# One block for mixing and experts, half of the receptance moved behind the experts, and recurrence weights loaded earlier, in a four-layer sequence model

### Which function is being tuned?

```python
# layer 1; shift_state is cond_1024
xprev = jnp.concatenate([shift_state[:, None, :], x[:, :-1]], axis=1)
dxprev = xprev - x
xk = x + dxprev * time_maa_k
xr = x + dxprev * time_maa_r
e_idx = token_ids.reshape(N).astype(jnp.int32) * HASH_PRIME % E
...
buf = jnp.zeros((E * C + 1, D), dtype=x.dtype).at[slot].set(xk_flat)
expert_in = buf[:E * C].reshape(E, C, D)
h = jnp.square(jax.nn.relu(jnp.einsum('ecd,edf->ecf', expert_in, w_key)))
expert_out = jnp.einsum('ecf,efd->ecd', h, w_value)
...
y = out_pad[slot].reshape(B, T, D)
r = jax.nn.sigmoid(jnp.einsum('btd,ed->bte', xr, w_recept))
return r * y
# and x = x + layer(x) for each of the four layers
```

### Which lines change?

The block that mixes and the block of the experts become one, with the loop over the two chunks unrolled. The receptance of the first chunk is made there, and the second chunk's xk is turned into rows in the middle of it; the receptance of the second chunk moves to `combine`, in halves before the transposes of either chunk. The first load of the experts' rows waits on the scatters themselves. The squared hidden rows overwrite the relu's tile, and the tiles of mixing and of the experts share one piece of memory. The weights of the recurrences are loaded behind the last uses of the experts' buffers, no longer in `combine`. The eight opening matmuls of a recurrence stage become 128 columns wide where they were 512.

```diff
 def recurrences(...):
...
             for n in range(8):
-                last = pe.matmul(k.banks[n][:, :], warm[:, 0:P], warm[:, :], start=True, stop=True)
+                last = pe.matmul(k.banks[n][:, 0:P], warm[:, 0:P], warm[:, 0:P], start=True, stop=True)
...
 def experts(nc, k, dram, m, recept, xr, wr):
...
             @block.sync
             def _(sp):
+                sp.dma_start(maa[:], dram["maa"]).then_inc(maa_in, 16)
+                sp.dma_start(wr[:], dram["w_recept"]).then_inc(recept_in, 16)
+                for s in range(2):
+                    sp.dma_start(key[s][:], dram["w_key"][s]).then_inc(key_in[s], 16)
+                    sp.dma_start(val[s][:], dram["w_value"][s]).then_inc(val_in[s], 16)
...
+                def load_gate(to, name, g):
+                    sp.dma_start(to[:, g], dram[name][g]).then_inc(k.gru_in, 16)
+
+                sp.wait_ge(xr_mixed, CM)
+                sp.wait_ge(k.scattered, 16 * TPC * CM * (m + 1))
                 load_x(0, 0)
                 load_x(1, 1)
...
                 next_val(less * 2, 0)
                 next_val(less * 2 + 1, 1)

+                sp.wait_ge(key_ps, less * (2 * FH) + 3 * FH)
+                load_leaky(sp, k, dram)
+                sp.wait_ge(key_ps, less * (2 * FH) + 4 * FH)
+                load_gate(k.ug, "ug", 0)
+                load_gate(k.ug, "ug", 1)
+                sp.wait_ge(val_ps, less * 2 + 5)
+                load_gate(k.ug, "ug", 2)
+                load_gate(k.wg, "wg", 0)
+                sp.wait_ge(val_ps, less * 2 + 6)
+                load_gate(k.wg, "wg", 1)
+                load_gate(k.wg, "wg", 2)
             @block.tensor
             def _(pe):
+                def rows_of(c):
+                    pe.wait_ge(mixed, c + 1)
+                    for n in range(TPC):
+                        if c > 0:
+                            pe.wait_ge(rows_ready, (c - 1) * TPC + n + 1)
+                        for o in range(KC):
+                            last = pe.transpose(k.banks[n][:, o * P:(o + 1) * P], xk[:, o, n // TH, (n % TH) * P:(n % TH + 1) * P], k.ident[:])
+                        last.then_inc(rows_t, 1)
+
+                rows_of(0)
+                pe.wait_ge(recept_in, 16)
+                pe.wait_ge(xr_mixed, 1)
+                for o in range(KC):
+                    if o == KC // 2:
+                        rows_of(1)
+                    receptance(pe, k.banks[4 + o], wr, xr[0], o).then_inc(r_ps, 1)
...
+            @block.scalar
+                def rows_of(c):
+                    if c > 0:
+                        act.wait_ge(rows_free, c)
+                    for n in range(TPC):
+                        act.wait_ge(rows_t, c * TPC + n + 1)
+                        act.activation(rows[:, n, :], k.banks[n][:, :], ACT.Copy).then_inc(rows_ready, 1)
...
 def combine(nc, k, dram, m, recept, xr, wr):
...
-        @block.sync
-        def _(sp):
-            load_leaky(sp, k, dram)
-            load_gru(sp, k, dram)
...
                     if i > 0:
                         dve.wait_ge(added, done - TPC)
+                        dve.wait_ge(r_ready, KC)
...
             for i in range(CM):
+                for o in range(i * (KC // CM), (i + 1) * (KC // CM)):
+                    receptance(pe, k.banks[4 + o], wr, xr[1], o).then_inc(r_ps, 1)
                 for n in range(TPC):
                     pe.wait_ge(k.gathered[i][n], 16 * m + 16)
+                    if i > 0:
+                        pe.wait_ge(r_ready, n + 1)
...
+        @block.scalar
+        def _(act):
+            for o in range(KC):
+                act.wait_ge(r_ps, o + 1)
+                act.activation(recept[1][:, o].rearrange("p t b -> p (t b)"), k.banks[4 + o][:, :], ACT.Sigmoid).then_inc(r_ready, 1)
...
+def receptance(pe, bank, wr, x, o):
+    for q in range(KC):
+        last = pe.matmul(bank[:, :], wr[:, q, o, :], x[:, q, :], start=(q == 0), stop=(q == KC - 1))
+    return last
```

More of the change, by code:

```diff
@@ L82, in load_leaky @@
     sp.dma_start(k.alpha[:], dram["alpha"]).then_inc(k.leaky_in, 16)
[L85 to L90, removed]
 def wait_alone(k, engine, sem, value):
@@ L834, in recurrences, with experts @@
     clear_semaphores(nc, sems + with_l * [k.leaky_in] + with_g * [k.gru_in])
-def experts(nc, k, dram, m, recept):
+def experts(nc, k, dram, m, recept, xr, wr):
     tag = k.next_run()
@@ L848, in experts, with piece @@
         maa = sb("maa", [P, 2, KC])
+        put = [[sb(f"put{c}_{n}", [P, 1], I32) for n in range(TPC)] for c in range(CM)]
+        shared = sb("shared", [P, 3 * KC * TOKC])
+        taken = 0
+        def piece(pattern, **axes):
+            nonlocal taken
+            size = 1
+            for n in axes.values():
+                size *= n
+            taken += size
+            return shared[:, taken - size:taken].rearrange(pattern, **axes)
+        dx = piece("p (t c b) -> p t c b", t=TC, c=KC, b=B)
+        xk = piece("p (c b t) -> p c b t", c=KC, b=B, t=TC)
+        rows = piece("p (n d) -> p n d", n=TPC, d=D)
+        taken = 0
+        xin = [piece("p (g c) -> p g c", g=NGT, c=P) for _ in range(2)]
+        xt = [piece("p (g q r) -> p g q r", g=NGT, q=KC, r=32) for _ in range(2)]
+        rel = [piece("p (h t) -> p h t", h=FH, t=NGT * P) for _ in range(2)]
+        hid = [piece("p (h g q r) -> p h g q r", h=FH, g=NGT, q=KC, r=32) for _ in range(2)]
+        yo = [piece("p (g c) -> p g c", g=NGT, c=P) for _ in range(2)]
         key, val = k.key, k.val
@@ L942, in experts @@
-        with ExitStack() as c2:
[L943 to L949, removed]
+        with ExitStack() as c2:
             x_in = [sem(f"m_x_in{s}") for s in range(2)]
@@ L1001, in _ @@
                 next_val(less * 2 + 1, 1)
+                sp.wait_ge(key_ps, less * (2 * FH) + 3 * FH)
[9 more added lines that the diff above has]
+                load_gate(k.wg, "wg", 2)
             @block.tensor
             def _(pe):
+                def rows_of(c):
[13 more added lines that the diff above has]
+                    receptance(pe, k.banks[4 + o], wr, xr[0], o).then_inc(r_ps, 1)
                 less = pairs_less_two(pe)
+                pe.wait_ge(rows_ready, CM * TPC)
                 def keys(item, s, loads):
@@ L1022, in values @@
                     pe.wait_ge(val_in[s], loads)
-                    pe.wait_ge(hid_ready, item * FH + FH)
+                    pe.wait_ge(hid_ready, item * FH + 3 * FH)
                     pe.wait_ge(yo_ready, item + 1)
@@ L1034, in _ @@
                 keys(0, 0, 16)
+                pe.wait_ge(r_ready, KC)
                 with pe.Fori(0, less + 1) as i:
@@ L1042, in _ @@
                 values(less * 2 + 3, 1, less * 16 + 32)
+            @block.gpsimd
+            def _(pool):
+                for c in range(CM):
+                    pool.wait_ge(idx_ready, c + 1)
+                    for n in range(TPC):
+                        wait_alone(k, pool, rows_ready, c * TPC + n + 1)
+                        pool.indirect_dma_start(out=dram["expert_in"][:, :], out_offset=bass.IndirectOffsetOnAxis(ap=put[c][n][:, 0:1], axis=0),
+                                                in_=rows[:, n, :], in_offset=None).then_inc(k.scattered, 16)
+                    wait_alone(k, pool, k.scattered, 16 * TPC * (m * CM + c + 1))
+                    pool.sem_inc(rows_free, 1)
             @block.scalar
             def _(act):
+                def rows_of(c):
+                    if c > 0:
+                        act.wait_ge(rows_free, c)
+                    for n in range(TPC):
+                        act.wait_ge(rows_t, c * TPC + n + 1)
+                        act.activation(rows[:, n, :], k.banks[n][:, :], ACT.Copy).then_inc(rows_ready, 1)
+                rows_of(0)
+                for o in range(KC):
+                    if o == KC // 2:
+                        rows_of(1)
+                    act.wait_ge(r_ps, o + 1)
+                    act.activation(recept[0][:, o].rearrange("p t b -> p (t b)"), k.banks[4 + o][:, :], ACT.Sigmoid).then_inc(r_ready, 1)
                 less = pairs_less_two(act)
@@ L1050, in relu @@
                         act.wait_ge(key_ps, item * FH + h + 1)
-                        act.wait_ge(sq_made, item * FH + h + 1)
+                        act.wait_ge(hid_ready, item * FH + h + 1)
                         act.activation(rel[s][:, h], k.banks[2 * s + h][:, 0:NGT * P], ACT.Relu).then_inc(rel_ready, 1)
@@ L1075, in _ @@
             def _(dve):
+                dve.sem_inc(hid_ready, 2 * FH)
+                dve.sem_inc(rel_ready, 2 * FH)
+                dve.sem_inc(yo_ready, 2)
+                dve.sem_inc(val_ps, 2)
+                for s in range(2):
+                    dve.sem_inc(y_out[s], 64)
+                dve.wait_ge(maa_in, 16)
+                for c in range(CM):
+                    n0 = (m * CM + c) * TH
+                    now = chunk_steps(k.A, m * CM + c)
```

(55 more changed lines are left out.)

### Where does the old version spend its time?

One profiled execution on the slowest core, in us unless ns is written; L12 is line 12 of the kernel. 1 busy time (PEld: TensorE's weight loads), 2 busy tenths in 40 slices (PEclk: granted clock), 3 DMA queues, 4 the chain that ended last, 5 costly groups with the idle time before them and its releaser, 6 DMA issues. The chain is left out here.

```text
span 10409.3 us, 670809 instructions
## 1 busy us (share of the span) xinstructions
PE 9814.8 (94%) x306953; PEld 8533.1 (82%) x306959; DVE 5486.5 (53%) x28385; ACT 3067.8 (29%) x16155; POOL 341.9 (3%) x999
## 2 busy tenths in 40 slices
PE   6888789999999889999999889999999889999999
PEld 4555589999999789999999779999999767777776
DVE  3444346666666346666666346666666245444543
ACT  2333213333333223333333123333333112222221
POOL 0000000000000000000000000000000000000000
PEclk9999999999999999999999999999999989999999
DMA  2101350000000430000000620000000710000000
GB/s 94 37 28 37 148 199 5 5 5 5 5 5 5 189 151 5 5 5 5 5 5 5 242 98 5 5 5 5 5 5 5 289 55 7 7 7 8 7 7 14
DMA packets 107584, 448.70 MB, mean 43 GB/s; under 512 B 14977, under 2 KB 64129, under 8 KB 79714
## 3 DMA queue, kind: packets, MB, share of 16 engines
q1 hardware_dynamic: 71138, 379.08, 9.4%
q10 hardware_dynamic: 28672, 12.60, 0.4%
q0 software_dynamic: 5120, 16.78, 0.4%
HBM read 360.11 MB, written 48.30 MB: 39 GB/s over the span
## 5 line engine op out<-in xcount | busy, mean ns | idle before, releaser
L165 PE MATMUL bank<-weights,h_gru 128*2 128x128 f32 x131072 | 4073.7, 274 | 73.1 <-DVE h_gru L814 39.1
L165 PEld LDWEIGHTS bank<-weights,h_gru 128*2 128x2 f32 x131072 | 3487.6, 110 | 571.1 <-DVE h_gru L814 523.5
L165 PE MATMUL bank<-weights,h_leaky 128*2 128x128 f32 (+1 forms) x65536 | 2273.5, 273 | 190.0 <-ACT h_leaky L693 181.7
L165 PE MATMUL bank<-weights,rh_run 128*2 128x128 f32 (+1 forms) x65536 | 2248.6, 273 | 3.9 <-issue 2.2
L165 PEld LDWEIGHTS bank<-weights,h_leaky 128*2 128x2 f32 (+1 forms) x65536 | 1820.0, 97 | 512.2 <-ACT h_leaky L693 468.3
L165 PEld LDWEIGHTS bank<-weights,rh_run 128*2 128x2 f32 (+1 forms) x65536 | 1772.4, 97 | 136.1 <-DVE rh_run L795 104.6
L792 DVE STREAM_TRANSPOSE r_t_run<-bank 128x64 f32<-128x64 f32 x4096 | 779.9, 229 | 954.5 <-PE bank L165 941.6
L677 ACT ACTIVATE cand_and_keep_run<-h_t_run 128x4 f32<-128x4 f32 x4096 | 696.8, 209 | 1567.0 <-DVE h_t_run L811 1566.8
L811 DVE STREAM_TRANSPOSE h_t_run<-bank 128x64 f32<-128x64 f32 x4096 | 780.7, 229 | 652.7 <-PE bank L165 652.6
L667 ACT ACTIVATE gate_r_run<-r_t_run 128x4 f32<-128x4 f32 x4096 | 690.6, 206 | 1239.9 <-DVE r_t_run L792 1223.0
L822 DVE STREAM_TRANSPOSE l_t_run<-bank 128x128 f32<-128x128 f32 (+1 forms) x2560 | 682.0, 282 | 547.5 <-PE bank L165 486.5
(11 more groups left out here) (159 smaller groups left out, 4524.5 us busy)
## 6 DMA issues: line engine op xcount, KB each, us to landing
weights<-in_w_key SPq DMA_DIRECT2D x64, 2048.0 KB, 13.2
weights<-in_w_value SPq DMA_DIRECT2D x64, 2048.0 KB, 14.2
ada_w_run<-in_w SPq DMA_DIRECT2D x16, 1024.0 KB
xin_run<-expert_in SPq DMA_DIRECT2D x256, 48.0 KB, 11.0
expert_out<-yo_run ACTq DMA_DIRECT2D x256, 48.0 KB, 7.4
weights<-in_wg SPq DMA_DIRECT2D x12, 1024.0 KB, 16.3
weights<-in_ug SPq DMA_DIRECT2D x12, 1024.0 KB, 22.4
expert_in<-zeros_run SPq DMA_DIRECT2D x16, 576.0 KB
```

The costliest lines, as they stand in the source:

```text
L165: last = pe.matmul(bank[32 * j:32 * j + m, 0:P], states[:, q - chunks.start, :], w[:, q, j * P:(j + 1) * P], start=False, stop=(q == KC - ...
```

### How fast was the old version?

| | |
|---|---|
| median of three runs | 10390.25 us (10390.05 to 10396.76) |
| profiled execution, its own time | 10411.07 us |
| profiled execution, span | 10409.3 us |
| TensorE matmul busy | 9814.8 us (94%) |
| VectorE busy | 5486.5 us (53%) |
| ScalarE busy | 3067.8 us (29%) |
| GpSimd busy | 341.9 us (3%) |
| mean granted TensorE clock | 0.985 of full speed |
| last mixture stage: mixing, 8099 to 8146 us | 47 us |
| its experts, 8151 to 8342 us | 191 us, DMA share 0.89, 339 GB/s |
| its combine, 8348 to 8375 us | 27 us, DMA share 0.94, granted clock 0.50 |

### What was predicted before the run?

The prediction took the four mixture stages, in series between the recurrences, to set the time: mixing -39, gathering +8, weight waits -6, opening matmuls -8, sum -45 us, giving 10345 us, range 10325 to 10368.

### Faster or slower?

New time over old: 1.0123, so slower.

The changed kernel takes 10518.4 us (median of five, 10480.1 to 10547.9), the kernel before 10390.3 us (10387.4 to 10396.8). The ratio is 1.0123, 95% interval 1.0102 to 1.0144: about 128 us slower, and scattered over 68 us where the kernel before scatters over 9. The profiled execution is the fastest of the five, 10480.1 us; that of the kernel before, 10411.1 us, lies 21 us above its median. So the profiles show 69 of the 128 us.

What follows compares the result with a forecast made beforehand.

Steps and rivals of the forecast that it cites:

- Everything behind it shifts with it: Mixture stages: the first expert load goes out about 9.8 us earlier, and all work after it moves earlier equally.
- Mixing: Four mixture stages: first expert load waits only for the scatter, going out about 9.8 us earlier each; -39 us.
- Gathering: First gather to last addition: takes the moved 14 us of receptance, TensorE decides; about 2 us longer each, +8 us.
- the rival on record: Gathering: slow TensorE runs moved receptance at 0.88 us a matmul, +56 us in all, near 10401 us; no separate chance given.
- Start of the recurrences: Recurrence starts: -6 us from shorter waiting for weights and -8 us from narrower opening matmuls at five starts.
- a shorter wait on the weights: Recurrence starts: one waited 8.36 us for ug, about 4 us behind everything else; -6 us in all.
- The narrower opening matmuls: Recurrence starts: opening matmuls a quarter as wide, seven took 3.19 us; about 1.6 us saved at each of five, -8 us.

### Why was the prediction wrong?

The forecast was 10345 us (10325 to 10368), 45 us faster; the kernel became 128 us slower.

**The main cause.** The place of TensorE's code for the experts' loop. With only 32 TensorE instructions added at the start of the program the changed kernel is no longer slower than the kernel before (ratio 1.000, 0.999 to 1.001, against 1.0123); with 256 added it is as slow as ever (1.0145, 1.0125 to 1.0166); and the kernel before, with none of the change but 112 instructions added, is slower by 0.84% (0.61 to 1.08%). The loop over pairs of experts has about 1550 TensorE instructions, 384 fp32 matmuls of 4 each and a few others. Its stalls come 256 instructions or a multiple apart, and the queue that brings instructions moves 16 KB packets. In the changed kernel the first stall comes after one matmul of the loop and the last before its final three, so the loop lies over eight such blocks. In the kernel before its first-pass stalls come after 185, 438 and 566 of 768 matmuls, so it lies over seven, and none of its later passes stalls so. Over eight, one pass now and then stalls at block after block, some 20 us each time, and TensorE stands still. Each such burst adds some nine packets to the instruction queue (2258 or 2260 without one, 2276 with two, 2295 with four, 2315 with six), about as many as the loop has blocks: its code is fetched again. The first of the four mixture stages has its own copy of the loop, which lies over seven blocks in every run, and it never had a burst. The changed kernel's profiled execution had four bursts, 80 us in all. It was the fastest of five; with 256 instructions added, an execution of 10575 us, close to that median of 10574, had six, 118 us. That the next block, fetched ahead behind the loop's end, pushes out the loop's first one would explain why only some passes are hit; no run shows it.

The Trainium skill, "Runtime: NRT & Kernel Launch", section "Instruction fetch mechanics", has instructions refilled in 16 KiB blocks of 256 and gives TensorE room for 2048, by an estimate from these figures eight blocks. The trace agrees on the block (stalls 256 instructions or a multiple apart, 37.00 MB in 2258 packets); on the room it shows that seven blocks ran without such stalls after the first pass, and eight did not. The same section also says that only two lines are held, beside a size of 32 KiB, which it gives for most other engines; the loop over seven blocks speaks against two for TensorE.

**"Everything behind it shifts with it": this step failed.** The prediction gave the experts the same duration after their earlier start. They took 880 us instead of 762 in the profiled execution, +118 us. With the 32 instructions added they took 776, so 104 of the 118 go with the bursts, 80 as their waits and the rest around them; with the weights' loads put back as well they took 757, which makes up for the other 14. The diff does change TensorE's instructions ahead of the loop, and the waits of the first pass stood in the trace of the kernel before, 128 matmuls or a multiple apart (37.4 us put down to "issue", time in which the engine waited for nothing that the profile shows); the prediction did not ask for them.

**Mixing, forecast -39 us: right, a little small.** From the first issue to the first load of experts' rows the four stages took 145.3 us instead of 193.3, -48 us. The load does go out as soon as the scatter has landed.

**Gathering, forecast +8 us: right where it looked, but a part was missing.** From the first gather to the last addition it is +4.5 us; the forecast's own times give 1.3 us a stage (8367.5 plus 8.0 against 8374.17), which it took as 2. The moved receptance ran at 0.56 us a matmul in its first half and 0.44 in the second (16 in 8.95 and 7.03 us in the last stage), so the rival on record, all of it at 0.88 us and a time near 10401 us, did not come about. Missing was the time from the last value matmul to the first gather, which the sum put at no change: 52.2 instead of 30.3 us, +22: the block ends when the last stores of the experts' rows have landed, and these now share the DMA with the weights of the recurrences. With the loads put back the four together take 30.0 us.

**Start of the recurrences, forecast -14 us at five starts: right in direction.** From the last addition to the first GRU matmul the four starts behind the mixture stages save 9.6 us. Of that, 5.8 lie before the first opening matmul, where the forecast had 6 for a shorter wait on the weights. The narrower opening matmuls give the other 3.8, about 1 us a start where the forecast had 1.6. That 1.6 is not what its rows give: eight matmuls at a quarter of the width would save some 2.7, and eight did go in 1.01 us where seven took 3.19, but the GRU's first matmul did not come earlier by as much.

**The loads of the weights.** The prediction took their moving forward as a gain, the 6 us of shorter waiting, and put its cost at nothing. With the 32 instructions added and the loads put back into `combine`, the kernel takes 10383.9 us against 10413.8 with the loads moved: the way to the first gather is back at 7.5 us a stage, the experts are 4.6 us a stage shorter, and `combine` is only 3.0 longer. So this part of the change costs about 30 us. With the code moved and the loads put back the kernel is 0.28% (0.19 to 0.38%) faster than the kernel before, about 27 us by the medians: faster, as was forecast, but by 27 of the 45 us. The profiled executions of the two, 10368.0 and 10411.1 us, differ by 43 us, all of it in the four stages (1121.7 against 1165.4); but that execution is the fastest of its ten, 16 us under their median. Outside the four stages the profiled executions of all these kernels take between 9227 and 9279 us, and no run shows why.

### What carries over to other kernels?

A long loop on TensorE can be sensitive to any edit ahead of it; this one ran well over seven blocks of 256 instructions and stalled in some passes over eight. Before forecasting, look in the trace for "issue" waits inside runs of matmuls that have no semaphore between them, and count how many blocks of 256 instructions the loop lies over before and after. When a change at another place makes a loop slower and more scattered at equal busy time, compare the packets of the instruction queue, and shift the code by some instructions, and by a whole block as a control, before looking for a cause in the data. A load moved forward "behind the last use" can cost more than it hides when the stores that end the block share the DMA with it.

### What did the runs show of the hardware?

A few instructions added far ahead of a loop, 32 where TensorE carries out some 614 thousand in all, moved the time of this kernel by about 1.2%, and 112 moved the kernel before by 0.84%. One refetch of the loop's code, begun under full DMA load (380 GB/s from 3566 to 3580 us in the changed kernel), stalled TensorE at five places for 2.2 to 6.9 us each, and in the middle of it the transfers themselves ran dry. A burst goes with some nine packets of the instruction queue. In the first stage, whose copy of the same loop lies elsewhere (in the changed kernel its first-pass waits come after 194, 322, 576 and 703 matmuls, so over seven blocks), there was no burst in any profiled execution.
